# A three-part language-model layer on one core: attention values in four column tiles, weights normalised on GpSimd, and a new order of calls

### Which function is being tuned?

```python
scores = x @ w_router
_, idx = jax.lax.top_k(scores, CAP)                 # CAP = 128 of the tokens
x_sel = jnp.take_along_axis(x, idx[:, :, None], axis=1)
h = rmsnorm(x_sel, g1)
qkv = (h @ W_qkv.T).reshape(Bq, CAP, 3, H, HD)      # H = 16 heads of HD = 16
q, k, v = jnp.moveaxis(qkv, 2, 0)
att = jnp.einsum('bqhd,bkhd->bhqk', q, k) / math.sqrt(HD)
att = jnp.where(mask, -jnp.inf, att)
att = jax.nn.softmax(att, axis=-1)
o = jnp.einsum('bhqk,bkhd->bqhd', att, v).reshape(Bq, CAP, Dq)
x_attn = o @ W_out.T
h2 = rmsnorm(x_sel + x_attn, g2)
x_ff = jax.nn.silu(h2 @ W1.T) * (h2 @ W2.T) @ W3.T
out = x.at[jnp.arange(Bq)[:, None], idx].set(x_sel + x_attn + x_ff)
```

### Which lines change?

It has three parts.

1. **Values.** `v_s` becomes `v_p`, which holds each head's 16 channels in one half of 32 columns whose other half is zero. In `values` the stationary operand is now `v_p` (128x32) and the transposed weights move (128 columns). Two heads add up in one 32-row column tile, and four column tiles make 128 channels; the result comes out with channels on partitions, in the layout that `w_out` wants. `turn_o` and `att_norm` are gone, and `o_out` copies from `bb[0]`.
2. **Normalising.** The division by the sums has to come before the transposes. `att_rec` takes four reciprocals on VectorE after each group, and `norm_att` multiplies the group's 128x512 weights by them on GpSimd, in place; `att_t` waits for that.
3. **Banks and order.** `w_out` writes to `bb[1]`, and the waits of `pick_rows` and `pick_t_rows` are exchanged with it. All five lists of calls are written in a new order.

```diff
+            def norm_att(s, g):
+                gp.wait_ge(arec_r, 4 * s + g + 1)
+                G.tensor_tensor(at[:, g % 2, :, :], at[:, g % 2, :, :],
+                                arec[:, 4 * g:4 * g + 4].unsqueeze(2).to_broadcast([P, 4, P]), ALU.mult)\
+                    .then_inc(anorm_r, 1)
...
-                copy(v_s[:], bb[0][:, 0:D], vp_r)
+                for r in range(2):
+                    copy(v_pairs[:, :, r, 16 * r:16 * r + 16],
+                         bb[0][:, 0:D].rearrange("p (g r c) -> p g r c", r=2, c=16)[:, :, r, :], vp_r)
...
-            def att_norm(s):
...
+            def att_rec(s, g):
+                dve.wait_ge(aexp_r, 16 * s + 4 * g + 4)
+                V.reciprocal(arec[:, 4 * g:4 * g + 4], asum[:, 4 * g:4 * g + 4]).then_inc(arec_r, 1)
...
             def att_t(s, g):
-                pe.wait_ge(aexp_r, 16 * s + 4 * g + 4)
+                pe.wait_ge(anorm_r, 4 * s + g + 1)
...
             def values(s):
-                for g in range(4):
-                    pe.wait_ge(att_tr, 4 * s + g + 1)
-                    for i in range(4):
-                        h = 4 * g + i
-                        m = T.matmul(bb[0][:, h * c:(h + 1) * c], at_t[:, g, i * P:(i + 1) * P], v_s[:, h * c:(h + 1) * c],
-                                     start=True, stop=True)
+                for a in range(2):
+                    pe.wait_ge(att_tr, 4 * s + 2 * a + 2)
+                    for r in range(2):
+                        for c in range(4):
+
+                            m = T.matmul(bb[0][32 * c:32 * c + 32, a * P:(a + 1) * P], v_p[:, 8 * a + 2 * c + r, :],
+                                         at_t[:, 2 * a + c // 2, (2 * (c % 2) + r) * P:(2 * (c % 2) + r + 1) * P],
+                                         start=(r == 0), stop=(r == 1), tile_position=(0, 32 * c))
...
-            def turn_o(s):
...
-                    m = T.matmul(bb[0][:, 0:D], o_t[:, a, :], wo[:, a, :], start=(a == 0), stop=(a == 1))
+                    m = T.matmul(bb[1][:, 0:D], o_t[:, a, :], wo[:, a, :], start=(a == 0), stop=(a == 1))
```

More of the change, by code:

```diff
@@ L1122, in step @@
                 if on[2]:
-                    att_max(s2, 0)
+                    rms1(s2)
                 if on[0]:
                     product(s0, 2)
+                if on[2]:
+                    rms1b(s2)
+                if on[0]:
+                    product(s0, 3)
+                    tap_sum(s0, 0)
                 if on[1]:
@@ L1128, in step @@
                 if on[0]:
-                    product(s0, 3)
-                    tap_sum(s0, 0)
-                if on[2]:
-                    att_max(s2, 1)
-                if on[0]:
                     tap_max(s0, 1)
+                if on[3]:
+                    gate(s3, 1)
                 if on[1]:
@@ L1453, in step @@
                 p0, p1, p2, p3, p4 = p, 1 - p, p, 1 - p, p
+                if on[4]:
+                    attend(s4, 3)
                 if on[2]:
+                    band_t(s2, 1)
+                if on[4]:
+                    att_t(s4, 2)
+                if on[1]:
+                    running(s1, p1)
+                if on[2]:
+                    convolve(s2, 0)
                     band_t(s2, 2)
                 if on[4]:
-                    turn_o(s4)
-                    w_out(s4)
+                    att_t(s4, 3)
+                    values(s4)
                 if on[2]:
                     band_t(s2, 3)
-                    convolve(s2, 0)
+                if on[4]:
+                    w_out(s4)
+                if on[1]:
+                    avg_by_token(s1)
+                if on[2]:
                     convolve(s2, 1)
                     band_t(s2, 4)
-                if on[1]:
-                    running(s1, p1)
                 if on[4]:
                     turn(s4, 1)
+                if on[1]:
+                    position(s1, 0)
                 if on[2]:
@@ L1513, in step @@
                     attend(s3, 2)
+                if on[4]:
+                    put_back(s4, p4, 1)
+                if on[3]:
                     att_t(s3, 1)
[L1515 to L1525 removed]
                 if on[1]:
                     band_t(s1, 0)
[L1528 to L1533 removed]
             pe.wait_ge(ids_in, 96)
```

313 lines of the change are left out of this document (150 added, 163 removed).

### What did one profiled run look like?

One profiled execution on the slowest core, in us unless ns is written; L12 is line 12 of the kernel. 1 busy time (PEld: TensorE's weight loads), 2 busy tenths in 40 slices (PEclk: granted clock), 3 DMA queues, 4 the chain that ended last, 5 costly groups with the idle time before them and its releaser, 6 DMA issues. The chain is left out here.

```text
span 1057.8 us, 24130 instructions
## 1 busy us (share of the span) xinstructions
PE 866.4 (82%) x8756; PEld 694.3 (66%) x8801; DVE 639.8 (60%) x1798; ACT 423.8 (40%) x1170; POOL 459.7 (43%) x381
## 2 busy tenths in 40 slices
PE   0435568998999898988989697979999897989785
PEld 0324445877777777767677576767777777777654
DVE  3322747677676658584867567675868576655521
ACT  0112235354535354443535254544545353524230
POOL 6142627372737253543627173635455370713200
PEclk9856869799989899987989899998999898979887
DMA  6135453637181909182463709091635437180100
GB/s 184 37 111 118 127 114 100 141 89 172 64 195 53 206 7 225 36 201 61 137 124 93 159 21 243 8 230 31 172 88 157 103 95 156 63 188 2 31 20 20
DMA packets 90258, 115.92 MB, mean 110 GB/s; under 512 B 9793, under 2 KB 69803, under 8 KB 90155
## 3 DMA queue, kind: packets, MB, share of 16 engines
q1 hardware_dynamic: 88106, 110.25, 42.4%
q0 software_dynamic: 2048, 4.20, 1.5%
HBM read 63.50 MB, written 50.92 MB: 108 GB/s over the span
## 5 line engine op out<-in xcount | busy, mean ns | idle before, releaser
L624 ACT ACTIVATE cols<-tb 128x512 f32<-128x512 f32 x128 | 76.4, 597 | 158.4 <-PE tb L1293 157.3
L1293 PE MATMUL tb<-eye,rows 128*128 128x128 f32 x512 | 98.1, 324 | 45.3 <-DMA rows<-band_scratch 25.7
L717 ACT ACTIVATE at<-bb,amax 128x128 f32<-128x128 f32 x256 | 90.5, 366 | 80.3 <-DVE amax L1024 80.1
L1293 PEld LDWEIGHTS tb<-eye,rows 128*128 128x128 f32 x512 | 72.2, 169 | 62.5 <-DMA rows<-band_scratch 28.0
L544 POOL TENSOR_TENSOR rr<-ms,half_neg 128x1 f32<-128x1 f32 x32 | 17.8, 557 | 218.1 <-DVE ms L1007 218.1
L1427 PE MATMUL fb<-h_t,w 128*128 128x128 f32 x768 | 103.7, 292 | 8.1 <-ACT h_t L624 5.3
L1427 PEld LDWEIGHTS fb<-h_t,w 128*128 128x128 f32 x768 | 97.0, 203 | 18.4 <-ACT h_t L624 9.3
L497 POOL TENSOR_TENSOR en<-en,stt_b 128x992 f32<-128x992 f32 x32 | 73.5, 2296 | 64.0 <-DVE en L898 64.0
L514 POOL TENSOR_TENSOR taps<-en,recs 128x496 f32<-128x496 f32 x64 | 68.0, 1085 | 64.4 <-DVE recs L914 64.4
L475 POOL DMA_INDIRECT emb<-in_embed,idx_now x64 | 67.0, 1047 | 57.4 <-DVE idx_now L839 42.8
L1307 PE MATMUL cb<-cols,win 128*32 128x32 f32 x4096 | 72.4, 232 | 22.3 <-DMA win<-avg_scratch 12.3
(11 more groups left out here) (149 smaller groups left out, 1864.8 us busy)
## 6 DMA issues: line engine op xcount, KB each, us to landing
band_scratch<-taps SPq DMA_DIRECT2D x32, 1025.0 KB, 5.3
rows<-band_scratch SPq DMA_DIRECT2D x128, 256.0 KB, 4.7
win<-avg_scratch SPq DMA_DIRECT2D x32, 512.0 KB, 9.3
avg_scratch<-avg_n SPq DMA_DIRECT2D x32, 256.0 KB, 4.6
out<-base SPq DMA_DIRECT2D x32, 256.0 KB, 4.5
sc_row<-score_scratch SPq DMA_DIRECT2D x16, 256.0 KB, 4.8
w<-in_w_t SPq DMA_DIRECT2D x2, 682.0 KB
emb<-in_embed,idx_now POOLq DMA_INDIRECT x64, 2.7
```

What stands on the lines that cost most here:

```text
L624: A.activation(dst, src, ACT.Copy if not kw else ACT.Identity, **kw).then_inc(name, 1)
L717: A.activation(at[:, g % 2, c, :], bb[0][:, c * P:(c + 1) * P], ACT.Exp, bias=amax[:, 4 * g + c:4 * g + c + 1], accum_out=asum[:, 4 * g + ...
L1293: m = T.transpose(tb[:, c * P:(c + 1) * P], rows[:, n // 2, (4 * (n % 2) + c) * P:(4 * (n % 2) + c + 1) * P], eye[:])
```

### How long did it take before?

| | before |
|---|---|
| median of 3 runs | 1061.24 us (1057.42 to 1063.31) |
| the profiled execution | 1059.62 us |
| its span in the profile | 1057.8 us |
| TensorE busy | 866.4 us, 82% |
| VectorE busy | 639.8 us, 60% |
| GpSimd busy | 459.7 us, 43% |
| ScalarE busy | 423.8 us, 40% |
| mean granted TensorE clock | 0.89 of full speed |

### What did the forecast say?

TensorE, busy 82%, was taken as the bound. A step without a jump saves 7.0 - 4.3 = 2.7 us; 10 x 2.7 + 3 x 1.0 + 5 = 35 us off 1059.6 gives 1024.6, stated as 1025, range 990 to 1056.

### Did it help?

Run time went down by 3.3%.

| | before | after |
|---|---|---|
| median, same chip | 1059.33 us (1056.88 to 1063.31) | 1025.05 us (1023.53 to 1025.71) |
| ratio, 95% interval | 1 | 0.967 (0.964 to 0.971) |
| the profiled execution's span | 1057.8 us | 1021.7 us |

What follows compares the result with a forecast made beforehand.

Steps and rivals of the forecast that it cites:

- I take 1.4: Values on TensorE: 1.4 us instead of 3.64, the middle of 0.55 and 2.2, saving 2.2 us a sequence.
- rival 2: Values on TensorE: column tiles do not run side by side, values stay at 3.6 us, total 1058; chance 0.07.
- the 2.72 us go: TensorE's wait for windows behind values and projection: 2.72 us vanish as SP issues averages and windows ahead of the taps.
- the 1.83 us go as well: TensorE's wait for the rows' second half: 1.83 us vanish, as the scores no longer stand ahead on SP.
- That makes 4.3 us of new waits in a step: TensorE's new waits for normalised weights and one more copy: 4.3 us a step, ends 0 and 12.
- Group 1: Second attention group: TensorE waits 1.4 us, a 7.3 us chain through taps, add_beta and norm_att against 5.9 us of work.
- group 2: Third attention group: the last two norm_att stand behind two rsqrt on GpSimd; wait put at 0.5 us.
- group 3: Last attention group: 6.2 us of maximum, exponentials, normalising and hand-offs against 4.5 us of TensorE work; wait 1.7 us.
- `product` and `position(s, 1)`: VectorE: product behind the first count puts the scores' 12 us way before position(s, 1); 0 to 3 us, none taken.
- 13 stretches between values in the middle, three of them with a jump: Middle of the kernel: ten stretches without a jump gain 2.7 us each, three with one gain 1.0 us each.
- Fill and drain: Start and end: two last sequences with 2.2 us less each and earlier windows in the fill, 5 us together.
- Rival 3: Attention on GpSimd becomes the bound: 9 us of new waits a step, slower at 1083 us; chance 0.12.

Runs made afterwards that it cites:

- functions alone: Changed functions (values, reciprocals, norm_att, banks) put into the call lists of the kernel before: 1143.03 us, 1.081 of the kernel before.
- experiment 10: Kernel before with only SP's list changed, averages and windows sent ahead of the taps: 1081.95 us, 1.027 of the kernel before.
- experiment 3: Changed kernel with VectorE's list cut ahead of att_max(s3, 3), so its jump back stands elsewhere: 1004.63 us, 0.951 of the kernel before.
- experiment 4: Changed kernel without norm_att, so the attention's weights stay unnormalised: 1009.0 us, 0.955 of the kernel before.
- experiments 7 and 9: Changed functions in the lists of the kernel before, then with reciprocals and norm_att of groups 1 to 3 placed earlier: 1143.03 and 1107.78 us.
- order alone: New call lists with the functions of the kernel before, att_norm and turn_o put back: 1094.68 us, 1.038 of the kernel before.
- experiment 5: Changed kernel with select moved ahead of product(s0, 1) on VectorE: 979.75 us, 0.930 of the kernel before.

### Why was the prediction right in total, and where it was wrong?

- **Values and transpose: right, with the copy in it.** "I take 1.4" met 1.40 us, and `turn_o` is gone. But the 1.40 are not all work, as the weight loads of one `values` show:

```profile
282.73 0.38 PEld L1418 LDWEIGHTS bb<-at_t,v_p 128*32 128x32 f32 x16 [0.17 <-issue]
...
283.49 0.38 PEld L1418 LDWEIGHTS bb<-at_t,v_p 128*32 128x32 f32 x16 [0.38 <-ACT at_t L639]
```

  The second half waits 0.38 us for the last copy of `at_t`, for which the prediction had 0.7 apart. The work is about 1.0 us, so that meeting 1.40 is partly chance; with functions alone, where this wait is mostly absent, one `values` took 1.08 us. Four records, one in each column tile, go every 110 ns (loads of 105 to 111 ns), so the tiles do run side by side and rival 2 is out. Whether columns or records set the 110 ns was not tried.
- **DMA waits: right in effect, incomplete in cause.** All waits in the middle went, as "the 2.72 us go" and "the 1.83 us go as well" said. The reason given was the place in SP's list alone. For the windows it holds: experiment 10 made that edit, and their wait went. For the rows it does not: there their wait rose from 25.7 to 44.5 us, and the kernel lost 2.7%. The step failed to list what `send_avg` and `load_windows` themselves wait for. In the change the convolution's new place on TensorE has to come to it; that is argued, as no run moved the convolution alone. The prediction also gave nothing for TensorE's clock. Before, the seven written-out stretches were granted 0.91 to 0.97, after it 0.97 to 1.00. The four with 54.2 to 55.3 us before were shortened by 3.0 us on average, the three with 57.7 to 59.0 us by 5.0 to 6.7 us. One of the three, before and after:

```profile
816.18:875.14 58.96, 53.68 (x549) 43.86 (x551) 39.13 (x110) 26.50 (x74) 28.35 (x24) 0.91 0.47 115
```

```profile
795.71:849.24 53.53, 49.89 (x550) 38.11 (x549) 42.44 (x112) 26.47 (x74) 30.50 (x27) 0.97 0.52 130
```

- **New waits: wrong in size and in kind.** "That makes 4.3 us of new waits in a step" held neither in place nor in amount. Group 1 had 1.0 us for 1.4, group 2 about 0.2 for 0.5, group 3 none for 1.7, and the copy 0.4 for 0.7. In their stead came 1.5 + 0.55 us for `select`, which the list of terms lacks. By accident the sums are near each other, 3.7 us for 4.3, and so an ordinary stretch came to 51.8 us against 52.7.
- **`product` and `position(s, 1)`: right.** The wait was put at 0 to 3 us a step and none was taken; the trace has 7.9 us in 5 places over the whole span. The scores' way was shorter than the 12 us that the prediction used: 8.2 us, from the start of the last score at 281.8 to the first count at 290.0.
- **The loop: wrong, by 16 us.** The step that failed is "13 stretches between values in the middle, three of them with a jump". Stretches with TensorE's jump have a mean of 58.8 us, a little less than the 60 that the prediction gives them. But the other three, for which it had 52.7, have 59.7, because VectorE now has stops at its jumps, 20.2 us in three places, between two calls that TensorE waits for. Experiment 3 shows that by taking them away. A jump was priced for the engine that is the bound, though each engine has one; for each list the question should have been what stands behind its jump. Why VectorE stops at its jump in the new list and not in the old one stays open.
- **Fill and drain: too small.** 12.1 us against 5. Together with the 10 us more in written-out stretches this made up for the 16 us of the loop. The fill was not followed up.
- **The rule on GpSimd.** `norm_att` measured 1041 ns, as `mask_keys` had, so the row was the better guide than the 1.4 us estimated from the Trainium skill, GPSIMD Engine Reference, section "Engine selection". Normalising cost 16.7 us in all, at TensorE's jumps and in the drain, and nothing in written-out stretches (experiment 4); the prediction had it as waits in every step.
- **Rival 3** did not come true in the change, but it did in experiments 7 and 9, at 1143 and 1108 us. It was a real danger, kept away by the new order.

The parts need each other: functions alone cost 5 to 8%, order alone 3.8%, and both together gain 3.3%. A part's price is thus no property of the part but of the lists around it.

### What carries over to other kernels?

When lists of calls are reordered, go through each engine's list and ask two things at every place that moved: whether the engine stops at the jump back of the loop and what stands behind it there, and which instruction of another engine is released just ahead of it. After a change that comes out as forecast, still compare the groups by line on every engine, above all those whose mean duration changed though nobody touched them; here that held over half of the gain still to be had. An edit that moves one call can be judged only with what that call itself waits for.

### What was not expected of the hardware?

- **A GpSimd addition can hold up an instruction of VectorE.** A select on VectorE (128x128, float32, one operand from SBUF and one value per partition) takes 281 to 284 ns, and up to 2329 ns beside a GpSimd addition of 128x992 that takes 2.28 us: it ends when the addition does. In experiment 5 `g_t` at L1072 (0.42 us) and the reduction at L923 (1.19 us) ran beside the same GpSimd operations at their usual length, so not every instruction of VectorE is held up. Whether the operation or its operands decide was not tried. The Trainium skill, SBUF — State Buffer, section "SBUF: two separate sides", says that VectorE in a two-port mode and GpSimd share one pair of ports as an exclusive lock, held for a whole instruction, with the other fully blocked. The trace agrees, by the 2.3 us; that the lock is the cause is argued from this agreement, while the runs show only that the selects are long where the additions run beside them, and short when moved away (experiment 5).
- **A jump back costs much more than a few instructions.** In the change TensorE stands for 4.1 to 4.5 us at each of its three jumps and VectorE for 6.2 to 7.7 us at each of its own; with the half clock afterwards and what hangs on it, they cost 43 us. But not every jump does so: in the kernel before VectorE shows no stop at any of its three. The Trainium skill, Runtime: NRT & Kernel Launch, section "Instruction fetch mechanics", says that a taken branch out of the fetched pages makes an engine wait for a fetch, and that full unrolling is preferred; the runs agree that the written-out kernel is the faster one, with 981.31 us against 1025.05; that the stops are such fetches no run shows.
